# Plain fp32 operands instead of high and low fp32r parts in the projections and the FFN of a gated attention block

### Which function is being tuned?

```python
q = (linear(layernorm(x), wq_w, wq_b)).reshape(B, L, 16, 16)      # B, L, D = 32, 128, 256
k = (linear(ctx, wk_w, wk_b)).reshape(B, L, 16, 16)
v = (linear(ctx, wv_w, wv_b)).reshape(B, L, 16, 16)
weights = softmax(einsum('bhid,bhjd->bhij', q, k) * 0.25)         # as the reference has it
out = einsum('bhij,bhjd->bhid', weights, v).reshape(B, L, 256)
x = x + tanh(g_xattn[0]) * linear(out, fo_w, fo_b)
w_ternary = clip(round(weight / scale), -1, 1)                    # scale = max(mean|weight|, 1e-5)
x = x + tanh(g_ffn[0]) * einsum('bsi,oi->bso', layernorm(x), w_ternary * scale)
```

### Which lines change?

The transposed activations `xc_t` and `x1_t`, the three projection weights and the FFN weights are kept once, as fp32, by ScalarE's copy alone. The subtractions that made the low parts leave VectorE. A projection chunk has two fp32 products where it had six fp32r products (high by high, high by low, low by high, for two halves of the contraction); an FFN tile has two fp32 products where it had four fp32r products. What waited for a low part now waits for the copy. The rest of the diff renames semaphores.

```diff
--- before.py
+++ after.py
@@ -63,8 +63,8 @@
         x1n = sb("x1n", [P, 2, D])
-        xc_t = sb("xc_t", [P, 2, 2, 2 * KC, N], F32R)
-        x1_t = sb("x1_t", [P, 2, 2, KC * L], F32R)
+        xc_t = sb("xc_t", [P, 2, 2 * KC, N])
+        x1_t = sb("x1_t", [P, 2, KC * L])
         nat = sb("nat", [P, 6, N])
@@ -85,11 +85,11 @@
         half_bias = sb("half_bias", [P, 2])
-        wq_t = sb("wq_t", [P, 2, KC, D], F32R)
-        wk_t = sb("wk_t", [P, 2, KC, D], F32R)
-        wv_t = sb("wv_t", [P, 2, KC, D], F32R)
+        wq_t = sb("wq_t", [P, KC, D])
+        wk_t = sb("wk_t", [P, KC, D])
+        wv_t = sb("wv_t", [P, KC, D])
         wo_t = sb("wo_t", [P, KC * D])
-        wf_t = sb("wf_t", [P, KC * D], F32R)
+        wf_t = sb("wf_t", [P, KC * D])
         bo_row = sb("bo_row", [P, D])
...
@@ -395,19 +393,19 @@
 
-            def weight_hi(i):
+            def keep_weight(i):
                 w, scale = ((wq_t, q_scale), (wk_t, 1.0), (wv_t, 1.0))[i]
                 act.wait_ge(w_transposed, i + 1)
                 src = w_bank[i][:, :]
-                to = w[:, 0, :, :].rearrange("p c d -> p (c d)")
+                to = w[:, :, :].rearrange("p c d -> p (c d)")
                 if i < 2:
                     src = head_minor(src)
                     to = to.rearrange("p (c d i) -> p c d i", c=KC, i=HEADS)
-                act.activation(to, src, ACT.Copy, scale=scale).then_inc(w_hi, 1)
+                act.activation(to, src, ACT.Copy, scale=scale).then_inc(w_kept, 1)
 
             def weights_of():
                 act.wait_ge(w_transposed, 4)
-                act.activation(wo_t[:, :], w_bank[3][:, :], ACT.Copy).then_inc(w_hi, 1)
+                act.activation(wo_t[:, :], w_bank[3][:, :], ACT.Copy).then_inc(w_kept, 1)
                 act.wait_ge(gates_loaded, 48)
@@ -446,19 +444,19 @@
                     o = t % GROUP * L
-                    act.activation(xc_t[:, g % 2, 0, :, o:o + L], tr_bank(t)[:, :].rearrange("p (b l) -> p b l", b=2 * KC),
-                                   ACT.Copy).then_inc(xc_hi, 1)
+                    act.activation(xc_t[:, g % 2, :, o:o + L], tr_bank(t)[:, :].rearrange("p (b l) -> p b l", b=2 * KC),
+                                   ACT.Copy).then_inc(xc_kept, 1)
                 if s == 1:
-                    weight_hi(0)
+                    keep_weight(0)
                 if s == 4:
-                    weight_hi(1)
-                    weight_hi(2)
+                    keep_weight(1)
+                    keep_weight(2)
                 o = at(s, "x1t")
                 if o is not None:
                     act.wait_ge(x1_turned, o + 1)
                     if o >= 2:
                         act.wait_ge(ffn_done, o - 1)
-                    act.activation(x1_t[:, o % 2, 0, :], p_x1t, ACT.Copy).then_inc(x1_hi, 1)
+                    act.activation(x1_t[:, o % 2, :], p_x1t, ACT.Copy).then_inc(x1_kept, 1)
                 n = at(s, "project")
...
@@ -500,18 +498,6 @@
                     dve.memset(v_z[32 * b:32 * b + 32, slot, b, HD, :], 1.0).then_inc(v_zeroed, 1)
-
-            def weight_lo(i, chunks):
-                w, scale = ((wq_t, q_scale), (wk_t, 1.0), (wv_t, 1.0))[i]
-                dve.wait_ge(w_hi, i + 1)
-                for kc in chunks:
-                    src = w_bank[i][:, kc * D:kc * D + D]
-                    hi, lo = w[:, 0, kc, :], w[:, 1, kc, :]
-                    if i < 2:
-                        src = src.rearrange("p (i d) -> p d i", i=HEADS)
-                        hi, lo = (v.rearrange("p (d i) -> p d i", i=HEADS) for v in (hi, lo))
-                    dve.scalar_tensor_tensor(out=lo, in0=src, scalar=scale, in1=hi.bitcast(F32),
-                                             op0=ALU.mult, op1=ALU.subtract).then_inc(w_ready, 1)
 
...
@@ -591,18 +577,6 @@
                     dve.transpose(to[:, v % GROUP, :, :, :, :], attn[:, :]).then_inc(attn_turned, 1)
-                t = at(s, "turn")
-                if t is not None:
-                    o = t % GROUP * L
-                    g = t // GROUP
-                    dve.wait_ge(xc_hi, t + 1)
-                    dve.tensor_tensor(xc_t[:, g % 2, 1, :, o:o + L], tr_bank(t)[:, :].rearrange("p (b l) -> p b l", b=2 * KC),
-                                      xc_t[:, g % 2, 0, :, o:o + L].bitcast(F32), ALU.subtract).then_inc(xc_lo, 1)
-                o = at(s, "x1t")
-                if o is not None:
-                    dve.wait_ge(x1_hi, o + 1)
-                    dve.tensor_tensor(x1_t[:, o % 2, 1, :], p_x1t, x1_t[:, o % 2, 0, :].bitcast(F32),
-                                      ALU.subtract).then_inc(x1_lo, 1)
                 o = at(s, "out")
@@ -615,12 +589,8 @@
                     dve.bn_aggr(mv[:, 2 + o % 2, :], stats[:, 2 + o % 2, :]).then_inc(mv2, 1)
-                if s in (2, 3):
-                    weight_lo(0, (s - 2,))
                 if s == 4:
                     small_constants()
-                if s in (5, 6):
-                    weight_lo(s - 4, range(KC))
                 if s == 6:
...
@@ -702,23 +672,19 @@
 
-            PARTS = ((0, 0), (0, 1), (1, 0))
-
             def project(g, c):
                 i = 6 * g + c
                 if g == 0 and c % KC == 0:
-                    pe.wait_ge(w_ready, c + KC)
+                    pe.wait_ge(w_kept, c // KC + 1)
                 if c == 0:
-                    pe.wait_ge(xc_lo, GROUP * (g + 1))
+                    pe.wait_ge(xc_kept, GROUP * (g + 1))
                 if i >= 2:
                     pe.wait_ge(nat_ready, i - 1)
                 w, src = ((wq_t, 0), (wk_t, KC), (wv_t, KC))[c // KC]
                 o = c % KC * P
                 for kc in range(KC):
-                    for ws, ms in PARTS:
-                        last = pe.matmul(p_proj[i % 2][:, :], w[:, ws, kc, o:o + P], xc_t[:, g % 2, ms, src + kc, :],
-                                         start=(kc == 0 and (ws, ms) == PARTS[0]),
-                                         stop=(kc == KC - 1 and (ws, ms) == PARTS[-1]))
+                    last = pe.matmul(p_proj[i % 2][:, :], w[:, kc, o:o + P], xc_t[:, g % 2, src + kc, :],
+                                     start=(kc == 0), stop=(kc == KC - 1))
                 last.then_inc(projected, 1)
...
@@ -773,14 +739,12 @@
                 if f is not None:
-                    pe.wait_ge(x1_lo, f + 1)
+                    pe.wait_ge(x1_kept, f + 1)
                     if f >= 1:
                         pe.wait_ge(y_ready, f)
                     for kc in range(KC):
-                        for part in range(2):
-                            last = pe.matmul(p_ffn[:, 0:D], x1_t[:, f % 2, part, kc * L:(kc + 1) * L],
-                                             wf_t[:, kc * D:(kc + 1) * D], start=(kc + part == 0),
-                                             stop=(kc == KC - 1 and part == 1))
+                        last = pe.matmul(p_ffn[:, 0:D], x1_t[:, f % 2, kc * L:(kc + 1) * L],
+                                         wf_t[:, kc * D:(kc + 1) * D], start=(kc == 0), stop=(kc == KC - 1))
                     last.then_inc(ffn_done, 1)
...
```

More of the change, by code:

```diff
@@ L127, in gated_block @@
         w_transposed = sem("w_transposed")
-        w_hi = sem("w_hi")
+        w_kept = sem("w_kept")
         abs_summed = sem("abs_summed")
@@ L131, in gated_block @@
         setup_chain = sem("setup_chain")
-        w_ready = sem("w_ready")
+        wf_ready = sem("wf_ready")
         gates_tanh = sem("gates_tanh")
@@ L144, in gated_block @@
         xc_turned = sem("xc_turned")
-        xc_hi = sem("xc_hi")
-        xc_lo = sem("xc_lo")
+        xc_kept = sem("xc_kept")
         projected = sem("projected")
@@ L160, in gated_block @@
         x1_turned = sem("x1_turned")
-        x1_hi = sem("x1_hi")
-        x1_lo = sem("x1_lo")
+        x1_kept = sem("x1_kept")
         ffn_done = sem("ffn_done")
@@ L470, in step @@
                         act.wait_ge(dve_const, 4)
-                        act.wait_ge(w_ready, 3 * KC + 1)
+                        act.wait_ge(wf_ready, 1)
                     if e >= 2:
@@ L548, in ternary_weights @@
                 dve.wait_ge(setup_chain, 7)
-                dve.tensor_tensor(wf_t[:, :], above, below, ALU.subtract).then_inc(w_ready, 1)
+                dve.tensor_tensor(wf_t[:, :], above, below, ALU.subtract).then_inc(wf_ready, 1)
             def step(s):
@@ L658, in scores @@
                 if e == 0:
-                    pe.wait_ge(xc_lo, 4)
+                    pe.wait_ge(xc_kept, 4)
                 else:
@@ L677, in turn_probs @@
                 else:
-                    pe.wait_ge(w_hi, 4)
+                    pe.wait_ge(w_kept, 4)
                 if begun(s, "x1t") > 0:
-                    pe.wait_ge(x1_lo, begun(s, "x1t"))
+                    pe.wait_ge(x1_kept, begun(s, "x1t"))
                 for s2 in range(2):
@@ L692, in values @@
                 else:
-                    pe.wait_ge(w_ready, 3 * KC + 1)
+                    pe.wait_ge(wf_ready, 1)
```

(10 more changed lines are left out.)

### What does the profiler show before the change?

How to read it: one execution, slowest core, us unless ns; L and a number is a source line. 1 busy time by engine, 2 the same in 40 slices (tenths; PEclk the granted TensorE clock), 3 DMA queues, 4 the chain that set the end, 5 groups by cost and what they waited for, 6 DMA issues and landing times. The chain is left out here.

```text
span 278.9 us, 7564 instructions
## 1 busy us (share of the span) xinstructions
PE 231.7 (83%) x2870; PEld 187.9 (67%) x2870; DVE 178.2 (64%) x448; ACT 97.3 (35%) x186; POOL 134.0 (48%) x302
## 2 busy tenths in 40 slices
PE   1597876998897999999999999999886998764652
PEld 1385764886776788778877887788765776643441
DVE  4567586565565866886688667556675778753341
ACT  4355346444442444434433443333321212210100
POOL 7654737423524565565555553433433363534521
PEclk9999599999999999999999999999999799996675
DMA  7569679897697978788977966694965024151001
GB/s 250 128 229 246 183 190 291 230 260 187 178 259 216 217 227 218 194 198 229 242 186 153 259 151 169 158 258 99 210 155 169 21 101 109 40 167 34 28 19 38
DMA packets 89060, 48.09 MB, mean 172 GB/s; under 512 B 71232, under 2 KB 84928, under 8 KB 89024
## 3 DMA queue, kind: packets, MB, share of 16 engines
q1 hardware_dynamic: 38272, 34.23, 43.6%
q10 hardware_dynamic: 50752, 13.37, 21.4%
HBM read 26.61 MB, written 20.97 MB: 171 GB/s over the span
## 5 line engine op out<-in xcount | busy, mean ns | idle before, releaser
L341 POOL TENSOR_SCALAR ln_c<-mv 128x1 f32<-128x1 f32 x64 | 14.5, 226 | 120.1 <-DVE mv L617 85.0
L438 ACT ACTIVATE nat<-p_proj,bias_col 128x512 f32<-128x512 f32 x48 | 33.6, 700 | 44.2 <-PE p_proj L719 44.0
L699 PE MATMUL p_value<-v_z,probs_t 128*32 128x68 f32 x1024 | 36.4, 294 | 6.2 <-ACT probs_t L475 6.2
L343 POOL TENSOR_TENSOR ln_c<-ln_c,neg_half 128x1 f32<-128x1 f32 x64 | 36.4, 568 | 5.3
L763 PE MATMUL p_out<-wo_t,attn_in 128*128 128x256 f32 x128 | 35.4, 402 | 3.2 <-DMA attn_in<-scratch_attn 3.2
L667 PE MATMUL p_score<-k_z,q_z 128*32 128x64 f32 x1024 | 37.0, 297 | 0.0
L475 ACT ACTIVATE probs_t<-p_tx,half_bias 128x256 f32<-128x256 f32 x64 | 26.9, 472 | 26.2 <-PE p_tx L682 13.9
L699 PEld LDWEIGHTS p_value<-v_z,probs_t 128*32 128x32 f32 x1024 | 29.4, 125 | 9.6 <-ACT probs_t L475 9.6
L449 ACT ACTIVATE xc_t<-p_tr 128x512 fp32r<-128x512 f32 x30 | 17.9, 597 | 44.7 <-PE p_tr L743 43.3
L667 PEld LDWEIGHTS p_score<-k_z,q_z 128*32 128x32 f32 x1024 | 28.5, 143 | 5.6 <-issue 2.5
L461 ACT ACTIVATE x_t<-p_tx 128x256 fp32r<-128x256 f32 x32 | 12.2, 382 | 53.3 <-PE p_tx L753 53.3
(11 more groups left out here) (83 smaller groups left out, 358.7 us busy)
## 6 DMA issues: line engine op xcount, KB each, us to landing
x_all<-in_x SPq DMA_DIRECT2D x32, 128.0 KB, 3.2
scratch_q<-nat ACTq DMA_DIRECT2D x16, 256.0 KB, 4.0
scratch_k<-nat ACTq DMA_DIRECT2D x16, 256.0 KB, 3.4
q_z<-scratch_q SPq DMA_DIRECT2D x16, 256.0 KB, 4.1
scratch_v<-nat ACTq DMA_DIRECT2D x16, 256.0 KB, 3.5
k_z<-scratch_k SPq DMA_DIRECT2D x64, 64.0 KB, 3.2
v_z<-scratch_v SPq DMA_DIRECT2D x32, 128.0 KB, 2.7
scratch_attn<-attn_t SPq DMA_DIRECT2D x8, 512.0 KB, 3.4
```

What stands on the lines that cost most here:

```text
L341: nc.gpsimd.tensor_scalar(c[:, 0:1], mv[:, slot, 1:2], LN_EPS, None, ALU.add).then_inc(chain, 1)
L343: nc.gpsimd.tensor_tensor(c[:, 1:2], c[:, 0:1], neg_half[:, :], ALU.pow).then_inc(chain, 1)
L438: act.activation(to, src, ACT.Identity, bias=bias_col[:, c:c + 1]).then_inc(nat_ready, 1)
L699: last = pe.matmul(cells[32 * sq:32 * sq + 32, s2, a, :, :], probs_t[:, v % 2, 8 * s2 + 2 * sq + a, :, :].rearrange("p x i -> p (x i)"), v ...
```

### How fast was the old version?

| | |
|---|---|
| time, median of three | 281.84 us (280.51 to 282.48) |
| profiled execution | 280.6 us, span 278.9 us |
| mean granted clock of TensorE | 0.941 of full speed |
| TensorE (PE) busy | 231.7 us, 83% of the span |
| TensorE weight loads (PEld) | 187.9 us, 67% |
| VectorE (DVE) busy | 178.2 us, 64% |
| ScalarE (ACT) busy | 97.3 us, 35% |
| GpSimd (POOL) busy | 134.0 us, 48% |
| projection products, line 719 | 28.5 + 26.1 + 25.9 us |
| FFN products, line 781 | 26.2 us |
| output projection, line 763 | 35.4 us |
| low part of `xc_t`, line 599 on VectorE | 20.3 us, 677 ns each |

### Faster or slower?

The edit cost 2.0% of the run time.

The changed kernel takes 287.73 us (median of four, 286.93 to 288.36) against 282.16 us for the kernel before (280.51 to 283.90) on the same chip: 5.6 us more, a ratio of 1.0195 with a 95% interval of 1.013 to 1.026. Three later series of the same two kernels gave 1.0188, 1.0212 and 1.0237. The forecast was 295 us, 13 us more than before. The ratios leave out slow executions, those more than 1.5% above the fastest of their kernel, and the medians do not; where the two differ, the ratio counts.

What follows compares the result with a forecast made beforehand. TensorE was taken to bound the kernel from about 60 to 230 us; 281.8 + 10 (projections) + 8 (FFN) - 3 (gaps filled) - 2 (start and tail) = 295 us, 8 in 10 between 287 and 303 us.

Steps and rivals of the forecast that it cites:

- The cost: TensorE-bound stretch: longer projection chunks add some 10 us, longer FFN tiles some 8 us, less about 3 us.
- gaps taken off: Bound stretch: a longer FFN fills TensorE's 0.36 us gaps, taking about 3 us off the FFN's some 8 us.
- the term for the give-back: Start and tail, where latency rules: the shorter chain without the subtractions gives back about 2 us.
- nearly nothing in the middle: Middle of the kernel: removing VectorE's subtractions of the low parts counts as nearly nothing, since VectorE has slack there.
- its 12 us of longer projections: All 48 projection chunks: +0.25 us each, +12 us, of which some 10 us fall where TensorE bounds.
- The way to the faster side that was named: About 25 full steps: dropping two subtractions shortens each by 0.7 us, ending near 278 us; faster by over 1%: 0.04.

### Why the prediction had the right direction and the wrong size

**The main cause of the outcome.** The kernel became 5.6 us slower because plain fp32 products take TensorE longer than the split fp32r products they replace, and it became only 5.6 us slower because the subtractions that made the low parts had held up the start and the steps behind the last projection. With the plain products alone, all subtractions kept, the kernel took 297.01 us against 282.96 us: 14.1 us of cost. The changed kernel stands at 1.019 to 1.024 of the kernel before in four series, this one at 1.050, so the missing subtractions give back 2.6 to 3.1% of 283 us, 7.4 to 8.8 us. The forecast had put this at about 2 us. The measured 287.73 us lies inside the stated range of 287 to 303 us, at its lower end; the width of the range did that, not the sum.

**The cost was right.** The prediction took the pace of a plain product from the output projection, 0.85 ns per column and record, and reckoned +0.25 us for a projection chunk and +0.40 us for an FFN tile, +15 us where TensorE bounds, gaps taken off. Measured: a chunk of four records at 0.429 us is 1.72 us against 1.49 us, an FFN tile 0.87 us against 0.47 us, and in all 14.1 us. By the Trainium skill, page "FP8 and Floating Point Precision", section "TensorE Precision Notes", true fp32 goes through the array in four passes. The trace agrees: a product of 512 columns, shown as two records, takes 2 x 0.429 = 0.858 us, which at the granted 2.4 GHz is 4.0 cycles for each column.

**The step that failed was the term for the give-back.** The prediction counted the subtractions as nearly nothing in the middle, since VectorE has slack there, and put "about 2 us" on the start and the tail, without a row or a sum for it. The give-back measured 7.4 to 8.8 us. In the full steps, those with projections, the slack is real: with and without the subtractions four of them take 29.74 and 29.78 us. In the other two stretches no price was read. The trace before held one: TensorE waits there 3.7 us in all for the FFN's subtraction, in steps behind the last projection, which ends at about 200 us; the prediction let TensorE bound the kernel until 230 us.

- The start. With only the subtraction for each transposed tile put back into the changed kernel, it took 296.59 us against 288.89 us, and 294.16 against 290.20 us in another series, with the first score product at 50.5 to 50.8 us instead of 46.8 to 47.2 us. Counted from the third projection chunk, that product comes after 28.0 to 28.1 us instead of 22.98 us, a value that six traces without this subtraction share: 5.0 to 5.1 us. There VectorE waits for ScalarE's copy of a tile, subtracts for 0.68 us, and only then lets TensorE have the bank and GpSimd the next tile's statistics. The weights' subtractions cost nothing (288.48 us against 288.89 us).
- The last steps. With only the FFN's subtraction put back the kernel took 293.48 us against 288.89 us. In a step without projections TensorE then waits 0.60 us for it before it may transpose the probabilities, and the step takes 5.14 us instead of 4.55 us; over the run these waits are 4.9 us.

A smaller miss lies in the start: the prediction left out some 2 of its 12 us of longer projections as hidden there, and without the subtractions most of that shows. From the third chunk to the first score product it took 21.53 us with the split products and 22.98 us with the plain ones.

**The way to the faster side that was named** was that VectorE's order of work stalls TensorE in some 25 full steps. The give-back came, but not there: with the split products and no subtractions four full steps took 113.93 - 86.95 = 26.98 us, in the kernel before 117.90 - 90.90 = 27.00 us.

**What stays open.** Which link of the tile's subtraction costs the 5.0 to 5.1 us in the start is settled in part. VectorE's wait for ScalarE's copy, without the work, lengthened the stretch from the third projection chunk to the first score product by 2.1 us; work of the same size without the wait by 1.6 us. Each counts, and the 1.4 us that the two together cost beyond their sum have no run of their own. In the kernel before, taking the statistics ahead of the subtraction shortened that stretch by 2.0 us and the time by 0.6%; moving 5.6 us of VectorE's clearing to ScalarE shortened it by 2.1 us and the time by 1.4%. Part of these two can be the clock, which was below full in other parts of the stretch each time. They fit a start in which whatever VectorE must do between two tiles counts, and do not prove it. In the times of four executions each, the wait alone and the work alone moved the ratio to before by 0.000 and 0.003, which is within their intervals, so these prices rest on one trace each. Where the 7.7 us of one series exceed the 5 us, no trace shows. The clock of TensorE is not the cause: with plain products and all subtractions its granted clock was full for the first 50 us, and the stretch took 28.12 us, as before.

### What carries over to other kernels?

Slack of an engine holds for the stretch in which it was read: a kernel that fills its pipeline, runs it and drains it has three stretches with limits of their own. What a change removes must be priced in each, by asking which buffer or bank its last reader lets go; the waits that the trace lists for the engine that bounds, taken stretch by stretch, are the first price. Where the start scatters, a count from a fixed block behind the arrival of the input, here the third projection chunk, shows differences of a microsecond that the first score product's own time hides. A change that adds work to the engine that bounds and removes work elsewhere is worth splitting: here each form is better somewhere, and plain FFN tiles in the steps that were not full, with the split products elsewhere and the clearing moved off VectorE, came to 0.978 of the kernel before, of which the moved clearing alone gave 0.986.

### What did the runs show of the hardware that was not expected?

A filler for TensorE's idle gaps did not lift its clock for good: it rose to 1.00 from 20 to 30 us, where it had been 0.89, and to 0.88 from 30 to 40 us, where it had been 0.77, and fell to 0.83 from 40 to 50 us, where it had been 1.00.

The start depends on when the input arrives. The first score product of the changed kernel came at 43.80, 46.75, 46.48 and 47.17 us in four profiled executions, a scatter of 3.4 us that a comparison of two single traces would take for an effect. VectorE's last wait for a tile of the input before the projections, named as a DMA of `x_all`, ended at 15.52, 17.03, 17.07 and 17.77 us in them; the first two projection chunks then took 3.74 us in the first and 4.83 to 5.13 us in the others, and from the third chunk on the four differ by 0.01 us up to the first score product. The end scatters as well: from the first step without projections to the end of the span they took 74.5, 72.3, 71.5 and 75.7 us.
